# Three selection-matrix building steps per group instead of two in the gated pass of a graph network

**Profiler page.** The page is one execution under the profiler, slowest core; times in us unless marked ns, Lnnn a source line. Parts: engine busy times, 40 slices in busy tenths (PEclk is TensorE's granted clock), DMA queues, the critical chain, the costliest instruction groups (busy, mean ns, idle before and its releaser), DMA issues.

```text
span 3690.8 us, 78073 instructions
## 1 busy us (share of the span) xinstructions
PE 3006.1 (81%) x26341; PEld 2919.7 (79%) x26341; DVE 2452.5 (66%) x11219; ACT 1200.0 (33%) x3417; POOL 2452.6 (66%) x2461
## 2 busy tenths in 40 slices
PE   3566677777777777777777777999999999999998
PEld 3466677777776777777777777899888999999998
DVE  4444577777777777777777777999998333344443
ACT  3233444445444444444444444222222000000000
POOL 1577777777777777777777773655554453577775
PEclk8788889899999899998999897999999999999999
DMA  5566656666676666666666664434344777777786
GB/s 151 158 156 163 161 157 191 188 198 199 194 196 200 187 193 189 193 192 187 199 195 198 197 201 122 144 135 143 111 145 151 283 294 286 265 294 289 285 305 218
DMA packets 416377, 730.39 MB, mean 198 GB/s; under 512 B 157969, under 2 KB 295521, under 8 KB 407895
## 3 DMA queue, kind: packets, MB, share of 16 engines
q1 hardware_dynamic: 280604, 443.33, 35.5%
q0 software_dynamic: 104128, 267.61, 26.3%
q10 hardware_dynamic: 31248, 14.48, 1.5%
HBM read 566.75 MB, written 178.24 MB: 202 GB/s over the span
## 4 chain that ended last, share of the span: by engine, by line
POOL 28%; PE 22%; DVE 17%; issue 13%; DMA 11%; ACT 6%; SPq 3%; ACTq 0%; POOLq 0%; DVEq 0%
POOL rows L842 18%; PE psA L1301 10%; POOL V L865 10%; DMA rows<-table,idx 5%; DVE psE L1648 4%; DVE rows L1774 4%; DMA A<-sums 3%; ACT V L1001 2%; PE psO L1273 2%; PE psN L1273 2%; PE psE L1212 2%; PE psE L1317 2%; DVE rows L1770 2%; DVE oh L1638 2%; PE psA L1225 1%
## 5 line engine op out<-in xcount | busy, mean ns | idle before, releaser
L842 POOL DMA_INDIRECT rows<-table,idx x1616 | 1610.2, 996 | 497.9 <-issue 471.3
L865 POOL DMA_INDIRECT V<-table,relr x792 | 799.4, 1009 | 480.1 <-issue 220.8
L1212 PE MATMUL psE<-rows,neg 128*128 128x128 f32 x3232 | 492.8, 299 | 297.1 <-DMA rows<-table,idx 296.7
L1212 PEld LDWEIGHTS psE<-rows,neg 128*128 128x128 f32 x3232 | 423.9, 205 | 328.9 <-DMA rows<-table,idx 328.2
L1225 PE MATMUL psA<-V,oh 128*128 128x131 f32 x3232 | 497.2, 302 | 68.8 <-ACT V L1001 68.7
L1001 ACT ACTIVATE V<-rows,V 128x128 f32<-128x128 f32 x1616 | 516.9, 390 | 13.1
L1225 PEld LDWEIGHTS psA<-V,oh 128*128 128x128 f32 x3232 | 451.9, 213 | 77.7 <-issue 45.7
L1648 DVE SCALAR_TENSOR_TENSOR psE<-psE,v_w 128x128 f32<-128x128 f32 x1616 | 419.6, 320 | 103.3 <-PE psE L1212 101.5
L996 ACT ACTIVATE V<-z,b2col 128x4 f32<-128x4 f32 x404 | 121.8, 301 | 1036.5 <-DVE psE L1648 1025.2
L1208 PE MATMUL psE<-pwin,ohT 128*128 128x128 bf16 x4848 | 363.7, 229 | 15.7 <-DMA pwin<-pwin_d 15.7
L1208 PEld LDWEIGHTS psE<-pwin,ohT 128*128 128x128 bf16 x4848 | 332.0, 104 | 24.9 <-issue 15.9
(11 more groups left out here) (190 smaller groups left out, 4788.3 us busy)
## 6 DMA issues: line engine op xcount, KB each, us to landing
A<-s_d SPq DMA_DIRECT2D x30, 3136.0 KB
H<-s_d SPq DMA_DIRECT2D x30, 3136.0 KB
relr<-relr_d SPq DMA_DIRECT2D x202, 256.0 KB
s_d<-A SPq DMA_DIRECT2D x57, 768.0 KB
s_d<-H SPq DMA_DIRECT2D x57, 768.0 KB
rows<-table,idx POOLq DMA_INDIRECT x1616
pwin<-pwin_d SPq DMA_DIRECT2D x202, 96.0 KB
s_d<-A SPq DMA_DIRECT2D x19, 832.0 KB
```

Source lines behind the costliest of these rows:

```text
L842: pool.indirect_dma_start(out=rows[u][:, j, :], out_offset=None, in_=tables[0], in_offset=bass.IndirectOffsetOnAxis(ap=idx[b][:, h * KU + ...
L865: pool.indirect_dma_start(out=g_slot[u][:, j, :], out_offset=None, in_=tables[n], in_offset=bass.IndirectOffsetOnAxis(ap=e_src[tile_no % 2 ...
L1212: done = pe.matmul(psE[h][:, j, :], neg[:, :], rows[u][:, j, 0:F], start=False, stop=(j == KU - 1))
```

**Timings so far.**

- time, median of 3 runs: 3691.51 us (3687.98 to 3694.19)
- the profiled execution: 3692.8 us, span 3690.8 us
- PE, PE weight load: 3006.1 us (81%), 2919.7 us (79%)
- DVE, POOL: 2452.5 us (66%), 2452.6 us (66%)
- ACT: 1200.0 us (33%)
- DMA: 730.39 MB, mean 198 GB/s

**Computes.**

```python
def _L0_gnn_ref(x, src, dst, W1, b1, W2, b2, W4, b4):
    theta = x[dst] - x[src]
    w = jax.nn.sigmoid(jax.nn.relu(theta @ W1 + b1) @ W2 + b2)
    agg = jax.ops.segment_sum(w * theta, dst, num_segments=n_nodes)
    indeg = jax.ops.segment_sum(jnp.ones((dst.shape[0], 1), x.dtype), dst, num_segments=n_nodes)
    return agg + indeg * (x @ W4 + b4)

def _gcn_conv(x, W, b, src, dst, ew):      # called twice, with a layer norm behind each
    h = x @ W
    ...                                    # self-loops of weight 1 are appended to s, d, w
    deg = jax.ops.segment_sum(w, d, num_segments=n)
    dinv = jax.lax.rsqrt(deg)
    norm = dinv[s] * w * dinv[d]
    return jax.ops.segment_sum(h[s] * norm[:, None], d, num_segments=n) + b

h = jnp.maximum(_layernorm(x), 0.0)
x = x + _L0_gnn_ref(h, src, dst, ...)
h = jnp.maximum(_layernorm(x), 0.0)
x = x + _L1_gnn_ref(h, edge_index, edge_weight, ...)
```

**Modification.** The second half of a group takes two building steps in place of one, so that 510 steps stand in the gated pass, 20 in the tail and 78 in the first convolution (608 as before). S of 33 tiles is stored ahead of the tail's last tile, where it was 22, and five dense tiles of the first convolution use S as it was built, where it was 16. In the first convolution 18 batches of gathered edges, where it was 63 of 99, stand in the building slots. On PE the steps of a half move ahead of the `apart` of the next group; on ACT their evictions move up by half a group. The one-hots of the pass get a third buffer, for which six vectors of the convolutions and W1|W4 share its memory; SP loads the vectors again once the building has left it, and DVE waits for them ahead of the first normalization.

```diff
-RING0 = 2
+RING0 = 3
-BUILD = (1, 1)
+BUILD = (1, 2)
...
-IN_A = 7 * BATCHES
+IN_A = 2 * BATCHES
...
-        W14 = sb("W14", [P, 2 * F])
+        spare = sb("spare", [P, 8 * F])
+        W14 = spare[:, 6 * F:8 * F]
...
-        vec = {n: sb("v_" + n, [P, F]) for n in ("b1", "w2", "b4", "c1", "gm1", "bt1", "c2", "gm2", "bt2")}
+        vec = {n: sb("v_" + n, [P, F]) for n in ("b1", "w2", "b4")}
+        LATE_VEC = (("c1", "L1_gnn_b1"), ("gm1", "L1_gnn_gamma1"), ("bt1", "L1_gnn_beta1"),
+                    ("c2", "L1_gnn_b2"), ("gm2", "L1_gnn_gamma2"), ("bt2", "L1_gnn_beta2"))
+        vec.update({n: spare[:, i * F:(i + 1) * F] for i, (n, _) in enumerate(LATE_VEC)})
...
+        early_a.append(spare[:, 0:PPS * P].rearrange("p (q a) -> p q a", q=PPS))
+        early_k.append(spare[:, PPS * P:PPS * (P + KEYS)].rearrange("p (q k) -> p q k", q=PPS))
...
@@ SP, after the tail
+                sp.wait_ge(sel_used, S1)
+                for n, name in LATE_VEC:
+                    sp.dma_start(vec[n][:, :], c[name].partition_broadcast(P)).then_inc(ld_const, 16)
...
@@ ACT, gated pass
-                        for at in STEP_AT.get((g, h), ()):
+                        for at in STEP_AT.get((g + h, 1 - h), ()):
                             build_act(at)
...
@@ PE, gated pass
                         if h == 1:
                             carry_over(g)
+                        for at in STEP_AT.get((g, h), ()):
+                            build_pe(at)
                         if g + 1 < NG:
                             apart(g + 1, h)
-                        for at in STEP_AT.get((g, h), ()):
-                            build_pe(at)
...
@@ DVE, first convolution
+                    if now == CHAIN[1][0]:
+                        dve.wait_ge(ld_const, 16 * 18)
                     if now < TA:
                         build_dve(S1 + now)
```

**Predicted.** DVE was to take the gated pass's pace over from POOL. From 3691 us, 221 saved in the first convolution, 120 added for DVE's pace and 15 for longer gathers gave 3605 us, range 3545 to 3700.

**Effect.** Run time went down by 3.0%.

The changed kernel takes 3583.55 us (median of 4 runs, 3570.14 to 3586.77) against 3690.95 us: ratio 0.9702, 95% interval 0.9675 to 0.9729. It is 107 us faster. The prediction said 3605 us, from 3545 to 3700.

A forecast was written before the change was run, and what follows sets the result against it.

The forecast's parts named there:

- The convolution saves 221 us: First convolution: 170 steps leave its building stage, 78 remain at 175 us, 34 tiles follow; 870 us becomes 649.
- the 474 forecast: First convolution's dense part: 34 tiles left to follow alone, at the second convolution's 13.9 us a tile, 474 us.
- POOL's gathers set the pace of the pass before: Gated pass before: 1341 gathers, busy 1346 us plus 386 us of issue, 98% of 1760 us, 10.5 us a group.
- DVE's work becomes 9.6 us a group: Gated pass: one more step costs DVE 1.66 us, giving 9.6 us a group against POOL's 10.5.
- Half of the wait for sums stays: Gated pass: DVE's wait, 6.8 us once in four groups, half stays, 0.9 us a group; 0.5 for ACT's roots and others.
- DVE takes the pace over from POOL: Gated pass: with waits DVE needs 11.0 to 11.2 us a group, so it sets the pace instead of POOL.
- PE and ACT stay below DVE: Gated pass: PE, with 2.4 us of a group to spare, and ACT do not set the pace.
- The pass pays 120 us for DVE's pace and 15 us for gathers that stores to HBM lengthen: Gated pass: 170 groups cost some 0.7 us more each, 120 us; stores of S may lengthen gathers, 15 us allowed.
- The way to the other side: Gated pass: DVE's waits stay whole, 2.5 us on 9.6, 12.1 a group; pass gains 272 us, 3742 us; slower 0.19.

**Why the prediction was right, and where its steps were not.**

The main cause of the 107 us: 170 building steps left a stage of the first convolution that DVE's and PE's work filled (before, DVE was busy 94% of it and PE 92%), and that stage became 373.5 us shorter (528.9 to 155.3 us). The dense products that ran beside them came back as 162.8 us (311.3 to 474.1). In the gated pass the same steps cost only 98.1 us, 0.58 us a group, because DVE had waits there to put them in: it got 1.57 us more work a group, and its waits fell by 1.0.

That needs the change's helpers: ACT evicts a step's product half a group earlier, PE forms it ahead of the next group's pre-activations, and the one-hots have a third buffer. The third step with none of them made the kernel take 3974.8 us; the helpers with only two steps took 3688.81 us, as before. The one that matters is ACT's: with the evictions alone in their old places the changed kernel took 4341.56 us. The steps bring the time, the place of the eviction lets them.

The prediction went through these steps:

- The convolution saves 221 us (78 steps at 2.24 us, then 34 tiles at 13.9 us). Held, but 20 us too large. The dense part measured 474.1 us, the 474 forecast. Building and dense part together save 210.7 us, and the drain and tail ahead of them lengthen by 9.3 us, so 201 us are left. The terms were taken between the bounds of stretches, so 26 us of the tail were counted into the 870 us of before, and a step was priced at 2.24 us where the trace has 2.14 from first to last. That DVE sets the pace of the building stage was read from its 523 busy us of 555; PE has 510 in the same stretch, and no run tells which of the two sets it.
- POOL's gathers set the pace of the pass before. The trace agrees: work and issue fill 98% of POOL. The 1341 gathers of this step are all of POOL's instructions in the stretch; 1330 of them gather rows, so a group took 10.6 us and not 10.5.
- DVE's work becomes 9.6 us a group. Held: it measured 9.57 (1595 us over 166.7 groups of 11.16 us).
- Half of the wait for sums stays, 0.9 us a group. Missed: 223.5 us stayed, 1.34 us a group of 1.66. The waits for ACT's roots, 53.6 us before, went instead. All of DVE's waits together fell from 2.6 to 1.6 us a group, where the prediction had 1.4 to 1.6.
- DVE takes the pace over from POOL. This step failed. POOL stayed full at 97%, as its gathers became longer, and both programs need nearly the same time. With DVE's wait for sums removed the 170 groups took 1849.7 us with POOL waiting for almost nobody; with a quarter of the gathers removed they took 1859.1 us with DVE setting the pace; with both as they are, 1897.2. The first is worth 48 us and the second 38 of the 98. That two nearly full programs coupled by buffers cost more than either alone fits these times; no run relieved both.
- PE and ACT stay below DVE. By busy time that held (80% and 50% of the pass, DVE 86%), but busy time was the wrong measure for them, as the ring in the last step shows.
- The pass pays 120 us for DVE's pace and 15 us for gathers that stores to HBM lengthen. It paid 98. The DMA share did not rise (0.68, then 0.67). But the gathers did lengthen, from 1004 to 1046 ns, 57 us over 1360 gathers if nothing hides it, and the cause was not the DMA engines: with DVE's wide comparison (128x512) left out they took 968 ns. Even then the 170 groups took 1820.7 us, 22 more than before, with less work on DVE than before; the cause of these 22 us stays open.
- The way to the other side was that DVE's waits stay whole, at 3742 us. The real danger was not among the terms of the sum: a ring through three engines in program order. A step's product lies in one of two PSUM banks. With three steps a group a bank is wanted again sooner. If its eviction stands on ACT behind the next half's gate, and on PE the next pre-activations stand behind the step that wants the bank, each gate waits for the eviction behind the gate before it. With ACT's evictions in their old places this ring set 15.5 us a group, where DVE's work and whole waits would have given 12.1. The prediction gives the helpers no term: it takes for granted that the third step fits into program order, and without ACT's earlier evictions it did not.

The sum came within 22 us partly by luck: a saving taken 20 us too large met a price taken 37 us too high.

The other two helpers are small once ACT's is there: with two buffers instead of three the kernel took 3629.88 us (ratio to before 0.9809 against 0.9702), DVE waiting 73 us for a buffer. With PE's steps in their old places it took 3599.18 us, ratio 0.9741 with an interval that overlaps that of the whole change, and the 170 groups took the same time to within 1 us. PE's new order is not harmless by itself: with it and the third buffer but without ACT's earlier evictions, the kernel is some 360 us slower than with none of the three (4341.56 against 3974.8 us).

**What to carry to other kernels.**

Work moved out of a full stage into one with slack costs only what the slack can't take in, and it is cheap only if no engine's program order ties it to the critical chain: before adding a unit of work, follow its buffers through every engine and ask whether release, reuse and next release make a ring. Look for the eviction, not the heavy work: here ACT was busy half of the pass and still decided some 750 us by where instructions of 0.48 us stood. Where the programs of two engines, waits included, need nearly the same time, as POOL's and DVE's 10.9 us a group here, relieving one shows the pace of the other.

**What the runs showed of the hardware.**

The length of a gather's instruction on POOL (128 rows by an indirect DMA) follows DVE's wide comparison, a tensor_tensor with both inputs in SBUF, 128x512 f32, 0.69 us. It took 956 ns in the groups without building steps, 1004 with two steps a group, 1046 with three, and 968 with three steps whose wide comparison was left out. In the trace of the changed kernel the 574 gathers of groups 32 to 201 that overlap one take 1111 ns, the other 786 take 998. The 98-column tensor_scalar comparisons, three times four a group, stayed in that experiment, where the groups without steps took 960, so these add little.

The changed kernel's trace also shows when a gather is held up. Of the 1360 gathers, 338 started while a wide comparison was running, and they took 1221 ns. In 236 the comparison began only after the gather had started, and they took 953, their median 946. The longer the comparison still had to run, the longer was the gather: 945 ns with less than 0.1 us left, 1261 with 0.4 to 0.5, 1455 with 0.6 or more. The kernel before has 1226 and 946 ns for the same two kinds. So the number of comparisons alone does not set the length: with three steps and none of the helpers, where POOL often waited for buffers, 164 gathers of 1360 started during a comparison, and the mean was 996 ns. Three comparisons and the gathers next to them:

```profile
1501.10 0.68 DVE L1779 TENSOR_TENSOR spare<-iota_row,tst 128x512 f32<-128x512 f32 x1
1504.48 0.71 DVE L1779 TENSOR_TENSOR diff<-iota_row,tst 128x512 f32<-128x512 f32 x1
1509.52 0.68 DVE L1779 TENSOR_TENSOR sel<-iota_row,tst 128x512 f32<-128x512 f32 x1
...
1501.48 1.12 POOL L851 DMA_INDIRECT rows<-table,idx  x1 [0.30 <-issue]
1504.47 0.95 POOL L851 DMA_INDIRECT rows<-table,idx  x1 [0.30 <-issue]
1509.64 1.38 POOL L851 DMA_INDIRECT rows<-table,idx  x1 [0.30 <-issue]
```

The first gather starts with 0.30 us of the comparison left, the second 0.01 us ahead of the comparison, the third with 0.56 us left. The wide comparison is not the only such instruction: the 102 gathers that started while DVE made ohT alone (L1636, a tensor_scalar comparison, 128x1024 bf16, in every kernel here) took 1065 ns, against 945 for the 205 that started while DVE ran nothing.

The Trainium skill, page "SBUF — State Buffer", section "Who interferes with whom", says that a tensor_tensor with both inputs in SBUF contends with GpSimd's reads, and infers that descriptor generation is spared, as it needs the write side. The first half fits these gathers if they read SBUF at their start, where the trace has the hold-up (1221 ns against 953). The inference is not contradicted: a comparison that begins later in the gather does not lengthen it.

Whether it is the read of the index that is held up, no run here shows.
